# A gated cross-attention and expert block: two GpSimd operations swapped, score products reordered, statistics and masks spread, padding stores shared by three queues

## The diff under test

GpSimd makes the two parts of the maximum of tile `n-2` ahead of the mask addition of tile `n-1`. Each half of the score products uses all four row groups of the array, with alternating column halves. x is loaded in three pieces (tiles 0 to 3, 4 to 7, 8 to 31), the last behind the bias of tile 3. Statistics: step 1 has none, step 2 has four tiles, steps 3 to 8 two each, steps 9 to 20 one each; the roots follow in steps 2, 5, 7, 9, 13, 17, 21. Masks of the later tiles are made in steps 4, 6, 8 instead of 1, 2, 3. The eight padding stores are issued by three engines (3 SP, 3 ScalarE, 2 GpSimd) instead of two (4 and 4). VectorE keeps three of the last transposed weights instead of six, ScalarE the rest.

```diff
-    W_LOOP = NE + 2
+    W_LOOP = NE + 3
@@ SP
-            sp.dma_start(x_all[:, 4:, :], x_t[:, 4:, :]).then_inc(s("ld_x"), 16)
+            sp.dma_start(x_all[:, 4:8, :], x_t[:, 4:8, :]).then_inc(s("ld_x"), 16)
             load_bias(2, 0)
             load_bias(3, 1)
+            sp.dma_start(x_all[:, 8:, :], x_t[:, 8:, :]).then_inc(s("ld_x8"), 16)
             load_context(4, 0)
...
-            for e in range(0, NE, 2):
+            for e in range(0, 3):
                 n = sp.value_load(counti[0:1, e:e + 1], min_val=0, max_val=e * REGION + B * T)
                 sp.dma_start(rows_dram[bass.ds(n, P), :], filler[:, :]).then_inc(s("fill"), 16)
-            sp.wait_ge(s("fill"), 16 * (NE + 1))
+            sp.wait_ge(s("fill"), 16 * (NE - 1))
+            sp.wait_ge(s("fill_pool"), 32)
@@ GpSimd, step(n, phase); the same lines are taken out behind the mask addition of p = n - 1
+                p = n - 2
+                if live(p):
+                    b = (par - 2) % 2
+
+                    wait(pool, "max_set", p + 1)
+                    wait(pool, "maxT_done", p - 1)
+                    nc.gpsimd.tensor_tensor(maxparts[:, b, 0], negmax[:, b], nought[:], ALU.add).then_inc(s("maxhi_set"), 1)
+                    wait(pool, "maxhi_set", p + 1)
+                    nc.gpsimd.tensor_tensor(maxparts[:, b, 1], negmax[:, b], maxparts[:, b, 0], ALU.subtract
+                                            ).then_inc(s("maxparts_set"), 1)
                 p = n - 1
...
-                if 1 <= n < NP // VB:
-                    token_roots(n)
+                if n in (2, 5, 7, 9, 13, 17, 21):
+                    token_roots((2, 5, 7, 9, 13, 17, 21).index(n) + 1)
...
             run_steps(pool, work)
+
+            pool.wait_ge(s("counts_int"), 1)
+            for e in range(6, NE):
+                n = pool.value_load(counti[0:1, e:e + 1], min_val=0, max_val=e * REGION + B * T)
+                pool.dma_start(rows_dram[bass.ds(n, P), :], filler[:, :]).then_inc(s("fill_pool"), 16)
@@ ScalarE
-                for e in range(1, NE, 2):
+                for e in range(3, 6):
...
             run_steps(act, work)
+            for w in range(W_LOOP + 3, 2 * NE):
+                keep_weights(w)
@@ VectorE
+            def token_statistics(first, end):
+
+                for p in range(first, end):
+                    if p in (0, 4, 8):
+                        dve.wait_ge(s({0: "ld_x0", 4: "ld_x", 8: "ld_x8"}[p]), 16)
+                    wait(dve, "ln1_meanvar", p - VB + 1)
+                    v.bn_stats(stats[:, p % VB], tile_of(x_all, p)).then_inc(s("ln1_stats"), 1)
+                for p in range(first, end):
+                    dve.wait_ge(s("ln1_stats"), p + 1)
+                    v.bn_aggr(ln1[:, p, 0:2], stats[:, p % VB]).then_inc(s("ln1_meanvar"), 1)
...
                 step(n, phase)
-                if 1 <= n < NP // VB:
-                    token_statistics(n)
-                if 1 <= n < 4:
-                    mask_keys(n)
+                if n == 2:
+                    token_statistics(4, 8)
+                if 3 <= n < 9:
+                    token_statistics(2 * n + 2, 2 * n + 4)
+                if 9 <= n < 21:
+                    token_statistics(n + 11, n + 12)
+                if n in (4, 6, 8):
+                    mask_keys(n // 2 - 1)
...
-            keep_weights(W_LOOP)
-            keep_weights(W_LOOP + 1)
+            for w in range(W_LOOP, W_LOOP + 3):
+                keep_weights(w)
             dve.wait_ge(s("b1sel_done"), 1)
             v.tensor_copy(b1sel[:].rearrange("p c k -> p (c k)"), b6[:, 0:FC * NT]).then_inc(s("b1sel_set"), 1)
-            for w in range(W_LOOP + 2, 2 * NE):
-                keep_weights(w)
@@ TensorE, scores(b, late)
                 for odd in range(2):
-                    r = slice(32 * (2 * odd + late), 32 * (2 * odd + late) + 32)
-                    for c in range(2):
-                        tok = slice(c * T, c * T + T)
-                        last = mm(score_ps[tok, odd, G * late:G * late + G, :], qT[r, b, tok], kblk[r, b, :, tok],
+                    for low in range(2):
+                        r = slice(32 * (2 * odd + low), 32 * (2 * odd + low) + 32)
+                        tok = slice((low ^ late) * T, (low ^ late) * T + T)
+                        last = mm(score_ps[tok, odd, G * low:G * low + G, :], qT[r, b, tok], kblk[r, b, :, tok],
                                   start=True, stop=True)
...
             turn_weights(W_LOOP)
+            turn_weights(W_LOOP + 1)
             pe.wait_ge(s("tile_cols"), 2)
...
-            turn_weights(W_LOOP + 1)
             turn_weights(W_LOOP + 2)
```

More of the change, by code:

```diff
@@ L260, in weights_of @@
         def weights_of(n):
-            ends = (0, 0, 2, 4, 6, 8, 9, 10, 10, 10)
+            ends = (0, 0, 2, 4, 6, 8, 9, 10, 11, 11)
             return range(ends[n - NP - 1], ends[n - NP]) if n > NP else ()
@@ L282, in tile_of @@
             return t[:, p, :] if isinstance(p, int) else t[:, bass.ds(p, 1), :].rearrange("p a e -> p (a e)")
-        for name in ("ld_pads ld_early ld_setup ld_late ld_w ld_x0 ld_x ld_ew bias0 bias1 fill").split():
+        for name in ("ld_pads ld_early ld_setup ld_late ld_w ld_x0 ld_x ld_x8 ld_ew bias0 bias1 fill fill_pool").split():
             s(name)
@@ L469, in step @@
                                             ALU.add).then_inc(s("bias_masked"), 1)
[L470 to L479, removed]
             def tile_constants():
@@ L706, in setup @@
                 dve.wait_ge(s("head_of"), 3)
-                v.tensor_reduce(in_slot[:], head_of[:].rearrange("p (g j) -> p j g", g=G), AX.X, ALU.add).then_inc(s("slot_set"), 1)
-                v.tensor_scalar(halfmask[:], halfmask[:], 0.5, None, ALU.mult).then_inc(s("half_set"), 1)
+                v.tensor_reduce(in_slot[:], head_of[:].rearrange("p (g j) -> p j g", g=G), AX.X, ALU.add).then_inc(s("bq_set"), 1)
+                v.tensor_scalar(halfmask[:], halfmask[:], 0.5, None, ALU.mult).then_inc(s("bq_set"), 1)
                 dve.wait_ge(s("setup_done"), 1)
@@ L713, in setup @@
                 v.tensor_copy(keepb[:], keep[:]).then_inc(s("keepb_set"), 1)
-                dve.wait_ge(s("half_set"), 1)
+                dve.wait_ge(s("bq_set"), 3)
                 dve.wait_ge(s("ld_pads"), 16)
@@ L768, in setup_late @@
                 v.tensor_scalar(seats_col[:], k_i[:], float(REGION), None, ALU.mult).then_inc(s("iota_set"), 1)
-                v.tensor_copy(k_col[:], k_i[:]).then_inc(s("const_set"), 1)
-                dve.wait_ge(s("iota_set"), 4)
+                v.tensor_copy(k_col[:], k_i[:]).then_inc(s("iota_set"), 1)
+                dve.wait_ge(s("iota_set"), 5)
                 dve.wait_ge(s("gate_tok_set"), 2)
@@ L946, in keep_weights @@
                 layer, e = weights(w)
[L947 to L960, removed]
+                v.tensor_copy(w2T[:, e * F:(e + 1) * F], weight_bank(w)).then_inc(s("ew_copied"), 1)
+            def token_statistics(first, end):
[7 more added lines that the diff above has]
+                    v.bn_aggr(ln1[:, p, 0:2], stats[:, p % VB]).then_inc(s("ln1_meanvar"), 1)
             def work(n, phase):
                 if isinstance(n, int) and n == -1:
-                    token_statistics(0)
+                    token_statistics(0, 4)
                     setup()
@@ L1225, in turn_weights @@
                 if w >= 4:
-                    pe.wait_ge(s("ew_hi"), w - 3)
+                    pe.wait_ge(s("ew_hi"), min(w - 3, W_LOOP))
+                    wait(pe, "ew_copied", w - 3 - W_LOOP)
                     pe.wait_ge(s("ew_lo"), lows_of(w - 3))
@@ L1280, in _ @@
             pe.wait_ge(s("b1sel_set"), 1)
-            pe.wait_ge(s("ew_hi"), 2 * NE)
+            pe.wait_ge(s("ew_hi"), W_LOOP + 2)
+            pe.wait_ge(s("ew_copied"), 3)
             pe.wait_ge(s("ew_lo"), NE)
```

## The program it belongs to

```python
# cross-attention; pad mask and attn_mask are given
scores = einsum('bhtd,bhsd->bhts', q, k) * scale + attn_mask
scores = where(pad, -inf, scores) + spatial_bias + directional_bias   # both are the same tensor
out    = softmax(scores) @ v
x = x + tanh(g_xattn) * (out @ Wo.T + bo)          # q from layernorm(x), k and v from ctx
# experts, top 1
h = layernorm(x)
e = argmax(h @ Wr.T + br)
x = x + tanh(g_ffn) * (relu(h @ W1[e].T + b1[e]) @ W2[e].T + b2[e])
```

## Baseline

| what | value |
| --- | --- |
| time, median of 3 (lowest to highest) | 346.1 us (345.89 to 347.61) |
| the profiled execution: own time, span | 347.35 us, 345.6 us |
| busy: PE, DVE, POOL, ACT | 298.1, 263.8, 215.0, 185.5 us |
| TensorE, 100 to 206 us | busy throughout, granted clock 1.00 |
| VectorE, 140 to 180 us | busy 35.84 of 40 us |
| GpSimd, 140 to 180 us | busy 33.20 of 40 us, and 0.57 us unnamed before each scatter |
| longest single wait of TensorE | 10.9 us, score products (L1071) until VectorE's first score addition (L793), at 34.14 us |
| score products L1071, 32 steps | 44.2 us of TensorE |
| GpSimd waiting for x statistics (L434 for L960) | 17.8 us in 5 waits, longest 10.7 |
| padding stores on SP's queue, first tile load | 243.29 to 246.96 us, 249.07 us |
| landing time of the one load of x tiles 4 to 31 | 10.9 us |

### One profiled run, no edit

How to read it: one execution, slowest core, us unless ns; L and a number is a source line. 1 busy time by engine, 2 the same in 40 slices (tenths; PEclk the granted TensorE clock), 3 DMA queues, 4 the chain that set the end, 5 groups by cost and what they waited for, 6 DMA issues and landing times. The chain is left out here.

```text
span 345.6 us, 11568 instructions
## 1 busy us (share of the span) xinstructions
PE 298.1 (86%) x3635; PEld 233.7 (68%) x3635; DVE 263.8 (76%) x853; ACT 185.5 (54%) x610; POOL 215.0 (62%) x366
## 2 busy tenths in 40 slices
PE   1560979899999999999999999866779999999990
PEld 1330547667767676868686867655669999998980
DVE  6329898787888888898888989669666777776750
ACT  0620344567878787878787877466024444444430
POOL 8405677967878787879787888536103544444442
PEclk9999998899999999999999999998559999999997
DMA  6993148569788787877676752001321222222200
GB/s 165 174 223 64 17 70 140 123 106 175 142 163 162 154 173 143 181 147 121 117 118 117 116 111 49 10 18 35 88 57 42 63 59 66 71 65 65 61 24 0
DMA packets 89241, 34.50 MB, mean 100 GB/s; under 512 B 70584, under 2 KB 86090, under 8 KB 89184
## 3 DMA queue, kind: packets, MB, share of 16 engines
q1 hardware_dynamic: 84896, 28.50, 44.1%
q0 software_dynamic: 2272, 4.33, 4.4%
q10 hardware_dynamic: 2016, 0.94, 1.2%
HBM read 28.80 MB, written 5.41 MB: 99 GB/s over the span
## 5 line engine op out<-in xcount | busy, mean ns | idle before, releaser
L467 POOL TENSOR_TENSOR bias_m<-bias_in,ffn_tiles 128x1024 f32<-128x1024 f32 x32 | 75.8, 2367 | 3.3 <-DMA bias_in<-in_fside_Bx16xSxS_dram 2.5
L505 POOL DMA_INDIRECT out_dram<-ffn_tiles,tile_in x39 | 37.8, 970 | 57.8 <-DVE ffn_tiles L1034 55.4
L1071 PE MATMUL score_ps<-kblk,qT 32*64 32x256 f32 x512 | 44.2, 416 | 11.0 <-DVE score L793 10.9
L1139 PE MATMUL scoreT_ps<-ident,score 128*128 128x128 f32 x256 | 51.2, 293 | 0.5 <-issue 0.4
L1141 PE MATMUL scoreT_ps<-maxT,pick 128*128 128x128 bf16 x256 | 48.3, 227 | 0.0
L1318 PE MATMUL bank<-w2T,ffn_tiles 128*128 x312 | 46.1, 292 | 0.0
L793 DVE SCALAR_TENSOR_TENSOR score<-bias_m,score_ps 128x1024 f32<-128x1024 f32 x32 | 39.1, 1221 | 8.6 <-PE score_ps L1071 8.3
L456 POOL DMA_INDIRECT routed_rows<-row_out,dest x32 | 32.8, 1024 | 18.8 <-issue 15.7
L1139 PEld LDWEIGHTS scoreT_ps<-ident,score 128*128 128x128 f32 x256 | 37.9, 148 | 6.1 <-issue 1.0
L1318 PEld LDWEIGHTS bank<-w2T,ffn_tiles 128*128 128x128 f32 x312 | 38.6, 194 | 2.7
L603 ACT ACTIVATE probT<-scoreT_ps 128x1024 f32<-128x1024 f32 x32 | 32.7, 1023 | 12.9 <-PE scoreT_ps L1141 12.9
(11 more groups left out here) (211 smaller groups left out, 793.1 us busy)
## 6 DMA issues: line engine op xcount, KB each, us to landing
bias_in<-in_fside_Bx16xSxS_dram SPq DMA_DIRECT2D x64, 256.0 KB, 4.7
tile_in<-routed_rows SPq DMA_DIRECT2D x39, 68.0 KB, 1.9
ctx_in<-in_ctx_dram SPq DMA_DIRECT2D x32, 64.0 KB, 4.4
w1raw<-in_L_ffn_W_dram SPq DMA_DIRECT2D x8, 256.0 KB, 4.5
w2raw<-in_L_ffn_W_dram SPq DMA_DIRECT2D x8, 256.0 KB, 4.1
out_dram<-ffn_tiles,tile_in POOLq DMA_INDIRECT x39
ffn_tiles<-in_mask_BxS_bf_dram ACTq DMA_DIRECT2D x1, 512.0 KB, 5.6
routed_rows<-row_out,dest POOLq DMA_INDIRECT x32, 3.6
```

The source lines that it names most:

```text
L467: nc.gpsimd.tensor_tensor(bias_m[:, b], bias_in[:, b], masks[:, p:p + 1, :].to_broadcast([P, H, T]), ALU.add).then_inc(s("bias_masked"), 1)
L505: nc.gpsimd.indirect_dma_start(out=out_rows, out_offset=bass.IndirectOffsetOnAxis(ap=tile_in[:, buf, W_ID:W_ID + 1].bitcast(U32), axis=0), ...
L1071: last = mm(score_ps[tok, odd, G * late:G * late + G, :], qT[r, b, tok], kblk[r, b, :, tok], start=True, stop=True)
L1139: mm(o, score[:, b, 2 * r:2 * r + 2, :].rearrange("p h s -> p (h s)"), ident[:], is_transpose=True, start=True, stop=False, skip_group_che ...
```

## Expected

Steady steps were taken as 5.7 us, TensorE busy throughout, GpSimd and VectorE nearly so, and 5.85 us with the swap's loop. Terms -6 + 3.5 + 2 - 1.5 = -2 us; likeliest put a little lower, 343.5 us, range 337 to 350.

## On the chip

Slower: a run takes 5.9% more time than it did.

The changed kernel takes 367.0 us (median of 4, 365.85 to 367.78) against 346.18 us (345.89 to 347.61): a ratio of 1.059, with a 95% interval of 1.055 to 1.063. It is slower by about 21 us. The profiled execution has a span of 364.2 us, against 345.6.

What follows compares the result with a forecast made beforehand.

Steps and rivals of the forecast that it cites:

- the closed loop: Steady steps: score addition, maximum, its two parts and mask addition in a ring of about 5.85 us; 0.15 us in some 24 steps, +3.5 us.
- the statistics and roots in steady steps: Steps 9 to 20 load VectorE with one tile's statistics, steps 13, 17, 21 load GpSimd with roots: +2 us.
- The start: Before the steady steps: earlier first score addition, less a wait for late x, plus lighter VectorE steps: -6 us.
- the first score addition about 7 us earlier: Start: with no statistics in step 1, VectorE's first score addition comes about 7 us earlier than 32.77 us.
- the wait for the late tiles of x: Start: statistics of step 3 wait for 24 tiles of x, issued at about 31 us; only 3 to 4 us kept.
- lighter VectorE steps 3 to 8: Start: masks and statistics spread out make these steps lighter, 2 to 3 us more gained.
- The end: End of the kernel: three queues for padding stores and fewer weight copies on VectorE before the first expert tile, -1.5 us.
- The score products, reordered over the row groups,: Steady steps: faster score products can't show, as the closed loop takes about 5.85 us; no gain counted.
- The strongest way to a slower kernel: Closed loop takes 6.1 us in each steady step, +0.4 us times 24, about 350 us in all; slower had chance 0.25.

## Looking back

### Why the prediction was wrong

The forecast was 343.5 us, no slower than 350; measured were 367.0 us. The main cause is the swap on GpSimd, which puts the mask addition (GpSimd, 2.35 us) over VectorE's small operation `ranked`, and `ranked` then does not end before the mask addition does. In the changed kernel with only the swap taken back the time is 342.5 us; with the swap kept and the constant `step_e`, an input of `ranked`, moved to PSUM it is 352.4 us. The swap alone in the old kernel turns 346.8 into 361.5 us. In the changed kernel it costs 23.3 us of the profiled span: 6.2 us before tile 8 and 17.7 us in tiles 8 to 31, with 0.6 us less behind them.

**The step that failed: that the swap costs a steady step 0.15 us, by the closed loop alone.** The forecast priced the swap at 3.5 us in all. It had seen that GpSimd's mask addition now waits for the maximum and that the next score addition waits for the mask addition: 1.22 us of addition, the normalisation, 1.21 us of maximum, half a microsecond for the two parts, 2.38 us of mask addition, 5.85 us in all. That loop is real: with the blocking described next removed, steps of 5.86 us were measured. What was missing is what VectorE does during the mask addition. The forecast's sum has no term for VectorE's short operations there. But `ranked`, a scalar_tensor_tensor on 8 columns with both `logit` and `step_e` in SBUF, stretched from 0.22 to 1.32 us in such a step and ended 0.03 us after the mask addition. What follows it (0.16 us `topf`, 0.23 us `onehot`, `seen`, and one tile's statistics) then comes behind the mask addition instead of beside it, and only then the next score addition. So the step is the loop plus the rest of VectorE's list: 5.86 us and some 0.9 us, measured 6.75 us; without statistics 6.36, and 6.35 with the swap alone.

That the place of the operands decides was shown by moving `step_e` to PSUM: `ranked` took 0.21 us in the middle of a mask addition, and the kernel 352.4 us instead of 367.0. For the mask addition this trace agrees with the Trainium skill, "SBUF — State Buffer", section "Who interferes with whom": a VectorE instruction with two SBUF inputs contends with a GpSimd instruction that reads SBUF, and the one that comes second waits for all of it. For a small GpSimd operation the traces do not show such a wait, and there the measurement decides: in the changed kernel `seen`, with two inputs in SBUF, took its usual 0.16 us inside a GpSimd operation on one column that reads SBUF too.

```profile
146.70 0.57 POOL L427 TENSOR_TENSOR row<-row,power 128x1 f32<-128x1 f32 x1
```

```profile
146.98 0.16 DVE L908 TENSOR_TENSOR seen<-seen,onehot 128x8 f16<-128x8 f16 x1
```

In the kernel before the same two engines ran the same operations. There the order kept them apart: the mask addition of 144.32 to 146.70 us lay over the maximum and the short operations behind it, each of which reads at most one tensor from SBUF, and `ranked` came only afterwards.

```profile
147.97 0.22 DVE L884 SCALAR_TENSOR_TENSOR ranked<-logit,top,step_e 128x8 f32<-128x8 f32 x1
```

**The shares of the 20.4 us that tiles 8 to 31 lost.** By the start times of the score additions, 133.1 us before and 153.5 after. All parts but the swap: 135.8 - 133.1 = 2.7 us (the forecast said 2, for the statistics and roots in steady steps); they lie before tile 24, as from tile 24 to tile 31 both kernels take 40.3 us. The closed loop: 141.2 - 135.8 = 5.4 us (the forecast said 3.5, as 0.15 us in each of 24 steps). Near as the sizes are, this is not how it came about: the step before was 5.79 us and not the 5.7 us that the forecast took, so the loop's common step of 5.86 us adds 0.07 us, some 1.6 us in all. Most of the rest lies in four steps of 7.3 to 7.6 us, those behind the extra roots on GpSimd, in which VectorE waits 1.6 to 2.0 us for the mask addition. The blocking: 153.5 - 141.2 = 12.3 us, and the forecast had no term for it.

**The start, 6 us gained by the forecast.** The forecast had three parts: the first score addition about 7 us earlier, 3 to 4 us of this left behind the wait for the late tiles of x, and 2 to 3 us more from lighter VectorE steps 3 to 8. In the changed kernel the first two came out: the first addition starts at 24.04 instead of 32.77 us, the load of the 24 late tiles is issued at 31.22 us and takes 10.3 us, VectorE waits 8.06 us for it, and the addition of tile 2 is 3.1 us earlier than before (42.19 against 45.29). The third failed: from tile 2 to tile 8 the kernel took 42.5 us where it took 39.6 before, and at tile 8 the gain is 0.2 us (84.73 against 84.89).

With the swap taken back the addition of tile 8 is 6.4 us earlier than before (78.49 us). That this is near 6 is luck, as two steps went another way. The load is issued at 22.16 us and VectorE does not wait for it at all, because the mask addition of tile 1, which releases the queue, need not wait for the maximum of tile 0: the swap itself makes that wait. And the steps that were to be lighter are not: the gain is 11.8 us at tile 4 (46.98 against 58.78) and shrinks by 5.4 us up to tile 8, mostly in two steps of 8.9 and 10.1 us. In the first, the two operations that make masks meet a mask addition (51.90 to 54.87 us) and take 3.69 us together, where they take 1.64 us two steps later. In the second, `seen`, with two inputs in SBUF, takes 2.34 us under a mask addition instead of 0.16.

```profile
51.86 3.69 DVE L732 SCALAR_TENSOR_TENSOR ffn_tiles<-ffn_tiles,halfmask 64x640 f32<-64x640 uint8 x2
```

**The end, 1.5 us gained by the forecast.** From the last score addition to the end of the span it is 126.0 us instead of 127.6, which is 1.6 us less, as forecast. Which of the edits gave it was not separated, and with the swap alone, which touches nothing there, it is 127.1 us, so 0.5 us of it may be scatter.

**The score products, reordered over the row groups,** were forecast not to show, and no run has them alone. Their matmuls took 410 ns each against 416, 43.5 us in all against 44.2.

**The other side as forecast.** The strongest way to a slower kernel was given as steps of 6.1 us, 350 us in all. It named the right place, but the steps took 6.35 to 6.75 us and the kernel 367.0, and the closed loop that it blamed gives only 5.86 us by itself.

**What stays open.** Without the swap, moving the operands to PSUM made the kernel 2.5 to 3.4 us faster, of which the profiled spans show 0.6; where the rest comes from is not shown. No run moved the input of `ranked` alone, without those of `onehot` and `seen`. In the changed kernel, though, neither of these two ran under the mask addition or was stretched (0.23 and 0.16 us), so the traces put the 12.3 us on `ranked`.

### What to carry to other kernels

When an operation on GpSimd that reads SBUF is moved in time, list what VectorE runs under it in the new place, and mark those with two inputs in SBUF: under an operation as long as this mask addition (2.35 us) even one on 8 columns ended no sooner than it did, and all that is queued behind it moves too. A tiny operation whose mean time has grown five times in a profile (224 to 1229 ns here) may be such a wait, counted as busy; see whether it ends together with an operation of GpSimd. Here the swap also took away the lead that GpSimd had over VectorE: the load of x that hangs on the mask addition was issued 9.1 us later, and extra work on GpSimd, the four extra roots, showed in full steps of 7.3 to 7.6 us where the others took 5.86 (measured with `step_e` in PSUM).

### What the runs showed of the hardware

A scalar_tensor_tensor of 128x8 with both tensor inputs in SBUF took 1.32 and 1.86 us in the two steps shown, beside a GpSimd tensor_tensor of 128x1024 (2.35 us), and 0.22 us where none ran beside it; with one of the inputs in PSUM and its per-partition scalar still in SBUF, 0.21 us beside it. GpSimd's side stretches as well. Its small `row` addition, started 0.90 us after VectorE's two operations that make masks from two tensors in SBUF, took 0.77 us where it takes 0.19 us otherwise, in the changed kernel:

```profile
60.71 2.49 DVE L732 SCALAR_TENSOR_TENSOR ffn_tiles<-ffn_tiles,halfmask 64x640 f32<-64x640 uint8 x2
```

```profile
61.61 0.77 POOL L424 TENSOR_TENSOR row<-row,eps 128x1 f32<-128x1 f32 x1
```

A cast from SBUF to SBUF, which has one input only, was held as well: the one of 64x128 to bf16 (`adds`) took 2.40 us in the kernel before, under a mask addition (28.12 to 30.45 us), and 0.22 us in the changed kernel with GpSimd idle.

```profile
28.14 2.40 DVE L735 CAST adds<-add_rest 64x128 bf16<-64x128 f32 x1
```
